# The queries' norm factor moved from the queries to the exponential's scale operand

**Profile.** The page is one execution under the profiler, slowest core; times in us unless marked ns, Lnnn a source line. Parts: engine busy times, 40 slices in busy tenths (PEclk is TensorE's granted clock), DMA queues, the critical chain, the costliest instruction groups (busy, mean ns, idle before and its releaser), DMA issues.

```text
span 1108.5 us, 25119 instructions; the slowest of 8 cores (1089.9 to 1108.5 us)
## 1 busy us (share of the span) xinstructions
PE 943.2 (85%) x10423; PEld 588.9 (53%) x10423; DVE 654.6 (59%) x1305; ACT 608.7 (55%) x1351; POOL 322.9 (29%) x440
## 2 busy tenths in 40 slices
PE   4677999888797579799988889699998999998995
PEld 4464445676654123344534445366765766666674
DVE  1983202985304899510356674667675778786873
ACT  2753313765223844221325555367786888887885
POOL 1012001011101000520112121646555667565561
PEclk9656999755577899999979999878887999999997
DMA  8000001200000000000023210411423242513130
GB/s 275 15 2 1 1 0 38 72 4 4 1 0 1 0 0 1 0 1 1 11 68 100 72 30 8 134 42 40 132 78 95 62 148 55 156 47 105 40 73 9
DMA packets 15329, 53.18 MB, mean 48 GB/s; under 512 B 2560, under 2 KB 5680, under 8 KB 13680
## 3 DMA queue, kind: packets, MB, share of 16 engines
q1 hardware_dynamic: 14121, 48.04, 15.2%
q10 hardware_dynamic: 1095, 3.54, 1.1%
HBM read 31.08 MB, written 1.35 MB: 29 GB/s over the span
## 4 chain that ended last, share of the span: by engine, by line
issue 27%; PE 26%; DVE 16%; ACT 12%; POOL 8%; DMA 6%; POOLq 2%; DVEq 1%; SPq 1%; ACTq 1%; PEldq 0%; PEld 0%
DVE arena L1292 5%; PE ps L1836 5%; DMA scr_m<-arena 3%; POOL arena L2328 3%; PE ps L1856 2%; ACT arena L2097 2%; ACT arena L2088 1%; DMA arena<-scr_m 1%; PE ps L1888 1%; ACT L2114 1%; PE ps L1865 1%; POOL arena L792 1%; DVE arena L2195 1%; PE ps L1177 1%; ACT L2127 1%
## 5 line engine op out<-in xcount | busy, mean ns | idle before, releaser
L1836 PE MATMUL ps<-arena,pack_tern 128*128 128x512 f32 x228 | 118.9, 661 | 12.2 <-ACT arena L2051 7.5
L881 PE MATMUL ps<-arena,pack_tern 128*128 128x512 f32 x256 | 110.4, 593 | 3.1 <-DVE arena L924 3.1
L265 POOL TENSOR_SCALAR rstd<-mv 128x2 f32<-128x2 f32 (+1 forms) x23 | 5.4, 235 | 344.8 <-DVE mv L232 344.3
L1588 DVE TENSOR_REDUCE arena<-ps 106x1 f32<-106x512 f32 x128 | 82.3, 686 | 38.0 <-PE ps L1395 36.6
L1177 PE MATMUL ps<-arena,pack_const 128*128 128x512 f32 x128 | 66.3, 646 | 21.7 <-DVE arena L1292 21.6
L2328 POOL TENSOR_TENSOR arena<-arena 128x1024 f32<-128x1024 f32 (+1 forms) x38 | 77.6, 2041 | 23.1 <-DVE arena L2200 23.0
L1550 ACT ACTIVATE arena<-ps 128x848 f32<-128x848 f32 x64 | 56.2, 877 | 49.4 <-PE ps L1416 48.7
L881 PEld LDWEIGHTS ps<-arena,pack_tern 128*128 128x128 f32 x256 | 48.5, 190 | 65.1 <-issue 60.3
L2088 ACT ACTIVATE arena<-ps,arena 128x64 f32<-128x64 f32 x304 | 66.3, 331 | 27.9 <-DVE arena L2218 27.9
L2338 POOL TENSOR_TENSOR arena<-arena 128x512 f32<-128x512 f32 (+1 forms) x57 | 75.2, 1333 | 5.5 <-issue 0.2
L1836 PEld LDWEIGHTS ps<-arena,pack_tern 128*128 128x128 f32 x228 | 44.2, 208 | 60.0 <-issue 43.8
(11 more groups left out here) (296 smaller groups left out, 2058.2 us busy)
## 6 DMA issues: line engine op xcount, KB each, us to landing
arena<-arena SPq DMA_DIRECT2D x57, 256.0 KB, 3.8
arena<-in_deep SPq DMA_DIRECT2D x5, 1600.0 KB, 9.4
pack_tern<-in_tern SPq DMA_DIRECT2D x2, 2888.0 KB, 14.9
arena<-in_deep SPq DMA_DIRECT2D x5, 1049.5 KB, 6.0
arena<-arena SPq DMA_DIRECT2D x32, 128.0 KB, 2.7
arena<-scr_k SPq DMA_DIRECT2D x16, 144.0 KB
arena<-in_deep ACTq DMA_DIRECT2D x3, 662.5 KB, 4.7
arena<-in_mod SPq DMA_DIRECT2D x4, 384.0 KB, 7.6
```

The costliest lines, as they stand in the source:

```text
L881: last = T.matmul(m.ps[:, n % 8, :], w[:, k, j * P:(j + 1) * P], src[:, k, cols], start=k == 0, stop=k == HB - 1)
L1588: V.tensor_reduce(f.mp[n % 2][:, j:j + 1], m.ps[0:QW, job_at(n, j) % 2, :], AX, ALU.max).then_inc(s["s_read"], 1)
L1836: last = T.matmul(m.ps[:, at + half, :], f.xa[:, f.at(t)], w.wqkv[:, j * INNER + half * BLK:j * INNER + (half + 1) * BLK], start=True, sto ...
```

**Timings so far.**

| What | Value |
|---|---|
| time, median of three | 1100.51 us |
| span of the profiled execution, slowest core | 1108.5 us (cores: 1089.9 to 1108.5) |
| busy PE / DVE / ACT / POOL | 943.2 / 654.6 / 608.7 / 322.9 us |
| granted TensorE clock, 720 to 760 / 760 to 800 / 800 to 840 / 840 to 880 us | 0.78 / 0.81 / 0.81 / 0.81 |
| granted TensorE clock, 880 to 960 / 960 to 1000 / 1000 to 1040 / 1040 to 1080 us | 1.00 / 1.00 / 0.96 / 1.00 |
| one visit at clock 0.81 (score products at 802.27 and at 822.46) | 20.2 us |
| one visit at full clock (score products at 963.21 and at 982.04) | 18.8 us |
| eight exponentials in a row (L2088) | 1.75 us from first start to last end |
| four activations with bias and scale columns in a row (L302, 128x128) | 1.65 us |
| reciprocal of 128x8 (L2228, VectorE) | 0.20 us |

**Task.**

```python
q, k, v = (sh(q), sh(k), sh(v))
q = l2norm(q) * qs          # t / max(norm(t), 1e-12)
k = l2norm(k) * ksc
q = q * cos * scale + rotate_half(q) * sin * scale
k = k * cos * inv + rotate_half(k) * sin * inv
sim = jnp.einsum('bhwie,bhwje->bhwij', bq, bk2) * QK_SCALE
sim = jnp.where(mask, -jnp.finfo(sim.dtype).max, sim)
attn = jax.nn.softmax(sim, -1)
out = jnp.einsum('bhwij,bhwje->bhwie', attn, bv2)
```

**Change tried.** The queries are no longer multiplied by their factor. The row maxima are taken over scores of unscaled queries, then VectorE multiplies the negated maxima by the factor, and each exponential takes the factor as its scale column beside the maximum as bias. The counter `rotated` is now raised by the addition of the sines, and VectorE waits for the clamped factors by way of the keys' count. The factors stay clamped by GpSimd, and the keys are scaled as before.

```diff
     def exponentials(t, j):
             last = A(f.prob[:, p, :], m.ps[:, SCORES_AT[j // 2] + j % 2, i * SPAN:(i + 1) * SPAN], ACT.Exp,
-                     bias=f.nmax[t % 2][:, p:p + 1])
+                     bias=f.nmax[t % 2][:, p:p + 1], scale=f.ss[t % 2][:, p:p + 1])
...
     def maxima(t, j):
-            last = V.tensor_reduce(f.nmax[t % 2][:, here]...
+            V.tensor_reduce(f.nmax[t % 2][:, here]...
-        last.then_inc(s["maxima"], 1)
+        if j == 0:
+            dve.wait_ge(s["rotated"], 3 * t + 2)
+        dve.drain()
+        V.tensor_tensor(f.nmax[t % 2][:, here], f.nmax[t % 2][:, here], f.ss[t % 2][:, here], ALU.mult).then_inc(s["maxima"], 1)
...
     (the loop of deep_gpsimd)
         if after:
-            add_sines(i + 1, 0)
+            add_sines(i + 1, 0).then_inc(s["rotated"], 1)
         if here:
             normalise(i, 1)
         if after:
             clamp(i + 1)
-            scale(i + 1, 0)
```

More of the change, by code:

```diff
@@ L2217, in maxima @@
             dve.wait_ge(s["scored"], 4 * t + j + e + 1)
-            last = V.tensor_reduce(f.nmax[t % 2][:, here].rearrange("p (i e) -> p e i", e=2)[:, e, :],
+            V.tensor_reduce(f.nmax[t % 2][:, here].rearrange("p (i e) -> p e i", e=2)[:, e, :],
                                    m.ps[:, SCORES_AT[j // 2] + e, 0:GROUP * SPAN].rearrange("p (h k) -> p h k", h=GROUP), AX,
                                    ALU.max, negate=True)
-        last.then_inc(s["maxima"], 1)
+        if j == 0:
+            dve.wait_ge(s["rotated"], 3 * t + 2)
+        dve.drain()
+        V.tensor_tensor(f.nmax[t % 2][:, here], f.nmax[t % 2][:, here], f.ss[t % 2][:, here], ALU.mult).then_inc(s["maxima"], 1)
     def reciprocals(t, j):
@@ L2327, in add_sines @@
         here = slice(j * INNER + part * HALF_INNER, (j + 1) * INNER - (j - part) * HALF_INNER)
-        G.tensor_tensor(f.rot[t % 2][:, here], f.rot[t % 2][:, here], f.sin[:, here], ALU.add)
+        return G.tensor_tensor(f.rot[t % 2][:, here], f.rot[t % 2][:, here], f.sin[:, here], ALU.add)
     def clamp(t):
```

**Predicted.** Full-clock visits were taken as bound by the chain over the first eight exponentials, row sums, query rotation and Pool, low-clock ones by TensorE. 11 + 2 us on 1100.5 gave 1113.5; predicted 1113 us, 80% range 1102 to 1123.

**After the run.** The edit cost 1.4% of the run time.

The change made the kernel slower. Time after over time before is 1.014, with a 95% interval of 1.008 to 1.020, against 1100.35 us before; that is some 15 us more, about 1116 us. The kernel's own times were 1114.11, 1118.36, 1145.79 and 1168.91 us: in the last two the cores of one die ran at a lower granted clock, and the ratio rests on the first two alone. The profiled execution took 1118.36 us and its slowest core spans 1116.5 us.

A forecast was written before the change was run, and what follows sets the result against it.

The forecast's parts named there:

- The main cause of the loss: Exponentials: a per-partition scale beside the bias adds about 80 to 90 ns each; eight on the chain cost 0.7 us.
- The removed scaling of the queries: GpSimd's 128x1024 multiplication, 1.9 us once a visit: ends no wait that matters, so removing it is worth about nothing.
- The drain and multiplication: Behind the row maxima: a drain and an eight-column multiplication on the path, 0.25 us a visit.
- The full-clock visit: Visit of 18.8 us: about 1.0 us more on each of some 11 visits, 11 us.
- the bound named: Full-clock chain: scores, row maxima, first eight exponentials, first row sums, query rotation, Pool, back to the exponentials' engine.
- the other eight: Exponentials off the chain: delay the squares by 0.7 us, using up ScalarE's idle 1.07 us of a visit.
- the term for visits at clock 0.81: Roughly 8 visits, TensorE nearly continuously busy: 0 to 1 us each, perhaps 0.3, 2 us in all.
- The rival: Exponentials swallow the second operand; TensorE gets full clock in 8 visits: -6.5 us, 1094 us; faster by over 0.5%: 0.06.

**Why the prediction was right, and where it missed.**

The change moved the queries' norm factor from one wide GpSimd multiplication a visit to the exponentials' scale column, behind a drain and a small VectorE multiplication. The main cause of the loss, as forecast: the scale column makes each of the 16 x 19 exponentials of 128x64 about 0.09 us longer. One took 331 ns with a bias column and 414 ns with both; eight in a row took 1.75 and 2.47 us. With the column alone added to the kernel before, the time was 1.0136 of it, and with the column alone taken out of the changed kernel 0.9979, where the whole change measured 1.014. In a steady full-clock visit the column is 0.87 us of the 1.10 us added, and the multiplication the other 0.23; nothing is left over for VectorE's new wait for the clamped factors or for GpSimd's order. The Trainium skill, "ScalarE: Activation LUTs", section "What ACT_TABLE_LOAD costs", says that each per-partition pointer operand adds about 93 ns to an activation. The 83 ns more for one exponential and (2.47 - 1.75) / 8 = 0.09 us for each of eight in a row lie close to that.

Point by point:

- The removed scaling of the queries was said to be worth about nothing. That is right for the steady visits (18.80 us without it, 18.81 with it), and wrong at the stage's entry, where it stood on the chain of waits once with 1.90 us. The waits put down to a line, summed over 19 visits, hid it, as the chain passed through the scaling to the next GpSimd operation and not to a waiting engine.
- The drain and multiplication were put at 0.25 us on a full-clock visit. Alone they measured 19.04 - 18.81 = 0.23 us.
- The full-clock visit was put at 1.0 us more, and it measured 19.91 - 18.81 = 1.10. The size is right; the bound named was not the one that set it. The prediction followed the path over the first eight exponentials, row sums and GpSimd (0.7 + 0.25), and said that the other eight cost 0.7 us of ScalarE's idle 1.07 us and nothing else. Those 1.07 us are two gaps, 0.62 and 0.45 us; with the column alone the second was still 0.39 us, so only about 0.6 us could be given. With the column on the first eight alone a visit grew by 0.72 us, with it on the last eight alone by 0.13, and with both by 0.87 (19.68 us): ScalarE is delayed by 2 x 0.72 us, gives back about 0.6, and the chain moves over to it. The multiplication's 0.23 us then adds to the 0.87.
- The step that missed most in size is the term for visits at clock 0.81, "0 to 1 us each, perhaps 0.3". They measured 21.10 - 20.17 = 0.93 us. There the squares waited only 0.65 us for TensorE before the change, and ScalarE was 1.44 + 0.24 = 1.68 us later. The other 1.0 us came out as 0.93 us of visit, since TensorE's values wait for the squares. The gap on the engine that is delayed (0.65 us, in the timeline) would have given this term nearly; the prediction set a small delay of the chain against a vague "under 1 us to spare". At that clock the column on the last eight alone (0.72 us on ScalarE) cost 0.01 us a visit, on all sixteen 0.70 us, and the multiplication alone 0.01: one slack, shared, and used up once.
- The rival was that short exponentials swallow the second operand and that TensorE, pausing more, is granted full clock more often. It fell in its first half at once (2.47 us for eight). As to its second half, visits at 0.81 are still there after the change, at 21.10 us; they came on two cores, against four before, but that number ran from none to four among the profiled kernels, with and without the column. With the column alone, the mean granted clock of all cores over the runs in its ratio was 0.878, against 0.879 for the kernel before timed beside it. So no gain of clock shows.

With the prediction's own count of 8 low-clock and 11 full-clock visits, the sum is thus 8 x 0.93 + 11 x 1.10 = 19.5 us instead of 13, less about 2 us at the entry. The seventh stretch between copies took another part of it up: instead of growing by 1.1 us it shrank, from 25.3 us to 23.8 on the average of the cores, and the fifteenth went from 20.1 to 19.9. What remains is near the measured 15 us. So it is in part luck that the forecast total came so near: the entry and these two stretches, which it didn't have, made up for much of the low-clock term that it had too small.

The seventh stretch is long because TensorE stands still for 2.0 to 5.6 us before the change (2.1 to 4.4 after), after the first of eight projections of 128x512 (L1836), and on most cores it then runs at a granted clock of 0.50 to 0.58 for 3 us. The profile puts the gap down to no engine ("issue"). On every core of all eight profiled executions a 16 KB packet of the instruction queue (q8) landed 1.2 to 1.6 us before TensorE went on, so the gap looks like a wait for instructions; no run tested this. The two cores that took only 21.6 and 22.0 us there after the change had gaps of 2.9 and 3.3 us and no fall of the clock. Whether the stretch shrank because of the change stays open.

**What to carry to other kernels.**

A scale isn't free when it is a column. It is paid for by each instruction: 83 ns more on an exponential of 64 columns, and (482 - 320) / 2 = 81 ns for each of two column operands on an activation of 128. So 16 short exponentials paid 1.44 us a visit on a nearly full engine in order to save 1.9 us on one with time to spare. Before work is moved, read on both engines who waits for them, and compare the delay with the idle gap just behind it; a path beside the longest one becomes the longest when its gap is smaller than the delay. And read the first pass of a loop by itself: what overlaps in the steady state may stand on the path there.

**What the runs showed of the hardware.**

The second column's cost isn't hidden when activations run back to back: starts of 128x64 exponentials lie (1.75 - 0.33) / 7 = 0.20 us apart with one column and (2.47 - 0.41) / 7 = 0.29 us with two.

In the stage's first visits TensorE runs on some cores at a granted clock of 0.81 that is steady there, and not a mixture of 1.2 and 2.4 GHz: on core 6 before the change, eleven windows of 5 us from 780 to 835 us read 0.81 each, and a matmul of 128x512 (L1836) took 698 ns in the median, against 592 at 1.00 (890 to 955 us).

This clock came to neighbouring cores together (0 and 1, 2 and 3, 4 and 5, 6 and 7), and it differed from one profiled execution to another: cores 2, 3, 6 and 7 before, 2 and 3 after, cores 0, 1, 4 and 5 with the multiplication alone, none with the queries' scaling taken away. It makes the last stage of a core some 8 us longer (355.8 against 347.6 us from first to last copy before), so the length of a visit at a given clock was the better measure here: it repeats within 0.05 us.
